# Other chunk sizes for the placement of edges in a graph network's sort stage

### What does this kernel compute?

```python
# layer 0, forward
w = relu(edge_attr @ fc0_w1 + fc0_b1) @ fc0_w2 + fc0_b2   # weights of every edge
x = node_attr[dst]
msg_s = einsum('ei,eij->ej', x, wa) * inv
msg_v = einsum('ei,eij,ec->ejc', x, wb, sh1) * inv
out = _seg_mean(concatenate([msg_s, msg_v]), src, N)      # mean over the edges of a node
# normalised, then a second convolution of the same kind with fc1, then layer 1:
m = silu(einsum('ei,ej,ijh->eh', node_features[col], edge_attr_e3nn, W_msg_tp) * norm_msg_tp)
agg = segment_sum(m @ W_msg_lin * norm_lin, row, num_segments=n_nodes)
```

### Which lines change?

The list of chunks is made in another way: 50, 100, 250, five of 500 and 225 columns in place of 250, 250, five of 500, 100 and 25. The steps, their operations and the number of chunks stay as they are.

```diff
-    even = C // STEP // 2 * 2 * STEP
-    chunks = [10 * STEP, 10 * STEP] + [min(20 * STEP, even - c) for c in range(20 * STEP, even, 20 * STEP)]
-    chunks += [C - even] if C > even else []
+    first = [2 * STEP, 4 * STEP, 10 * STEP]
+    chunks = first + [20 * STEP] * ((C - sum(first)) // (20 * STEP))
+    chunks += [C - sum(chunks)] if C > sum(chunks) else []
```

### Where does the old version spend its time?

How to read it: one execution, slowest core, us unless ns; L and a number is a source line. 1 busy time by engine, 2 the same in 40 slices (tenths; PEclk the granted TensorE clock), 3 DMA queues, 4 the chain that set the end, 5 groups by cost and what they waited for, 6 DMA issues and landing times. The chain is left out here.

```text
span 17808.2 us, 278833 instructions
## 1 busy us (share of the span) xinstructions
PE 12813.9 (72%) x66958; PEld 9647.9 (54%) x66958; DVE 9818.6 (55%) x20096; ACT 6540.2 (37%) x20075; POOL 12603.0 (71%) x13236
## 2 busy tenths in 40 slices
PE   5777777766899999999799999999963333333335
PEld 3555555554666666666466666666643333333332
DVE  7554444444566666666366666666634444444443
ACT  0222222222566666666366666666620000000000
POOL 3777777777777777777377777777737777777772
PEclk7555555555666666666666666666655555555555
DMA  1222222222333333333622222222262222222225
GB/s 62 81 84 86 86 86 86 86 86 77 54 53 53 52 53 53 53 53 53 84 50 50 49 50 50 50 50 50 50 65 61 61 61 61 61 61 61 61 60 50
DMA packets 2041412, 1109.15 MB, mean 62 GB/s; under 512 B 1738942, under 2 KB 1912400, under 8 KB 2037648
## 3 DMA queue, kind: packets, MB, share of 16 engines
q0 software_dynamic: 474288, 561.20, 16.2%
q1 hardware_dynamic: 1567044, 547.00, 14.2%
HBM read 755.67 MB, written 351.12 MB: 62 GB/s over the span
## 5 line engine op out<-in xcount | busy, mean ns | idle before, releaser
L982 POOL DMA_INDIRECT xs_c<-table,at_c x6656 | 6282.7, 944 | 2326.9 <-issue 1991.3
L1060 PE MATMUL ps<-w_part_c,hid_c 97*128 97x320 bf16 x19968 | 4657.5, 408 | 632.4 <-DVE prod_c L1107 602.2
L1316 POOL DMA_INDIRECT ys<-table,at x3328 | 3164.9, 951 | 1256.1 <-issue 898.1
L627 POOL DMA_INDIRECT rec_sorted<-rec,to x3125 | 3027.1, 969 | 1049.5 <-issue 945.1
L1060 PEld LDWEIGHTS ps<-w_part_c,hid_c 97*128 97x128 bf16 x19968 | 2495.5, 130 | 2195.1 <-DVE prod_c L1107 684.2
L1107 DVE TENSOR_TENSOR prod_c<-ps,xs_c 128x640 f32<-128x640 f32 x3328 | 2606.5, 820 | 1611.7 <-DMA xs_c<-table,at_c 1274.3
L1359 PE MATMUL ps<-msg,owns 128*128 128x16 f32 x6656 | 1558.9, 375 | 2680.6 <-ACT sums_sb L1343 2643.6
L1359 PEld LDWEIGHTS ps<-msg,owns 128*128 128x128 f32 x6656 | 1481.9, 328 | 2758.5 <-ACT sums_sb L1343 1392.1
L1072 PEld LDWEIGHTS ps<-msg_c,owns_c 128*128 128x128 f32 x13312 | 2362.7, 261 | 410.2 <-DVE msg_c L1122 124.5
L1115 DVE TENSOR_REDUCE msg_c<-prod_c 128x40 f32<-128x640 f32 (+1 forms) x3328 | 2555.5, 810 | 0.0
L1072 PE MATMUL ps<-msg_c,owns_c 128*128 128x29 f32 (+1 forms) x13312 | 2271.4, 314 | 145.6 <-DVE msg_c L1122 90.1
(11 more groups left out here) (230 smaller groups left out, 10477.8 us busy)
## 6 DMA issues: line engine op xcount, KB each, us to landing
recs_c<-rec_sorted SPq DMA_DIRECT2D x3328, 85.0 KB
xs_c<-table,at_c POOLq DMA_INDIRECT x6656
in<-in_ea SPq DMA_DIRECT2D x125, 600.0 KB
ys<-table,at POOLq DMA_INDIRECT x3328
rec_sorted<-rec,to POOLq DMA_INDIRECT x3125
part<-sums SPq DMA_DIRECT2D x16, 1664.0 KB
sums<-sums_c SPq DMA_DIRECT2D x832, 29.0 KB
part<-sums SPq DMA_DIRECT2D x8, 3016.0 KB
```

Of the source, the lines that this page charges most:

```text
L627: nc.gpsimd.indirect_dma_start(out=rec_rows, out_offset=bass.IndirectOffsetOnAxis(ap=to[:, s, k:k + 1], axis=0), in_=rec[:, s, k, :], in_o ...
L982: nc.gpsimd.indirect_dma_start(out=xs[:, slot, t, :], out_offset=None, in_=tab_d, in_offset=bass.IndirectOffsetOnAxis(ap=at[:, slot, t:t + ...
L1060: last = nc.tensor.matmul(ps[:, 2 + t, 0:320], hid[:, n[1] % 2, t, part // 2, :], w_part[:, part, :], start=(part == 0), stop=(part == 2))
L1316: nc.gpsimd.indirect_dma_start(out=ys[:, slot, t, :], out_offset=None, in_=tab_d, in_offset=bass.IndirectOffsetOnAxis(ap=at[:, slot, t:t + ...
```

### How long did it take before?

| what | before |
| --- | --- |
| time, median of 3 runs | 17800.72 us (17797.85 to 17809.66) |
| span of the profiled execution | 17808.2 us |
| busy: TensorE, VectorE | 12813.9 us (72%), 9818.6 us (55%) |
| busy: GpSimd, ScalarE | 12603.0 us (71%), 6540.2 us (37%) |
| scatter of records, GpSimd (line 627) | 3125 x 969 ns, 3027.1 us |

### Did it help?

Change in run time: +0.22%.

The changed kernel takes 17841.72 us (median of 13 runs, 17831.48 to 17849.66) against 17800.72 us before (13 runs, 17793.60 to 17809.66): 41 us more, a ratio of 1.0022 with a 95% interval of 1.0014 to 1.003. It is slower, by little, and in the direction and about by the size that was forecast.

The account below looks back on a forecast made before the run. The prediction took GpSimd's scatters to pace the sort stage, the only one affected. Losses of 58 and 56 us less gains of 26, 31 and 7 us made 50 us more: 17852 us, range 17815 to 17890 us.

Parts of the forecast that it names:

- What paces the stage: Sorting edges into records: GpSimd's scatters set the pace, 31.6 us for a step of 25, with no later slack to recover.
- The opening: Placements ahead of all steps: a hundred at 50 columns, 0.73 us instead of 0.99 us each, save about 26 us.
- The steps with fifty placements: First two steps: ten placements to a batch, 12.3 us a batch, 62 us a step, 58 us more than before together.
- The next four steps, with 25 placements of 250 columns each: Four steps behind the first two: five placements to a batch, about 9.4 us, 47 us a step, 56 us more together.
- The end: Four late steps before the last: each had lost 7.8 us to GpSimd's pace, so the change saves 31 us.
- The fewer early steps with ten placements: Early steps ran at 33.3 us with ten placements each; four of them run without their excess, saving about 7 us.
- strongest way to the other side: Early placements hide behind TensorE and ScalarE at 0.6 us each, so losses halve and the time stays at 17800 us.

### Why was the prediction right, and where its terms were off?

The main cause: the change starts with two steps that each carry fifty placements of the next chunk, and four that carry 25, in series with their batches. GpSimd, which sets the pace of this stage with 31.6 us for a step's 25 scatters, waits 90.8 us in the six steps after the first, against 8.5 us before. With the old start put back and an end without steps full of placements, the kernel took 17765.28 us; the new start therefore costs 76 us of the measured 17841.72 us, and the new end gives back 35 us. With the chunk of 50 columns alone left out, the kernel took 17785.83 us, so adding that chunk costs 56 us of the 76. The trace of the changed kernel splits the 81.4 us by which its seventh step starts late, against the 33.3 us that one of these steps took before, into about 48.6 us in the two steps with fifty placements, 54.6 us in the four with 25 and 3.7 us in the one behind them, less 25.4 us that the opening, the hundred placements ahead of all steps, became shorter. Less the 9.9 us that fewer steps with ten placements give back, that is 71.5 us by the trace, against the 76 us by the medians.

Point by point:

- **What paces the stage.** The forecast took GpSimd's scatters as the pace, with no slack in which a delay could be made good. That held: the last scatter starts 37.7 us later, and a kernel with two more steps of fifty placements had its last scatter at 4563.9 us, another 48.1 us later: a delay at the start is still there 4 ms on. The forecast's reason, that only two record buffers stand between, is not shown: the waits end with the records themselves, and no run had more buffers. The Trainium skill, in "Perfetto Trace Analysis", section Optimization Strategy, advises to look within one regime for the gaps on the engine that matters and for what ends them; the trace agrees, since six gaps on GpSimd, 90.8 us against 8.5 us before, stand behind the delay of 81.4 us, while its busy share over the whole span stayed at 71%.
- **The opening.** One hundred placements of 50 columns in place of 250 were to save 26 us, with 0.73 us for each. The last of them started at 375.1 us in place of 400.5 us, 25.4 us sooner. The 0.73 us came out, but the forecast shows no row behind it, only about 0.7 us for any narrow placement; inside a step the same placement took 0.56 us, so that it came out this closely is partly luck. All of the gain went into the first step: its first scatter came 58.7 us after that last placement, not 32.1 us, and so started at 433.8 us against 432.6 us.
- **The steps with fifty placements.** They were forecast at 62 us each, as five batches of 5.1 us and nine placements of 0.8 us, and at 58 us more than before for the two. The second took 55.3 us, with 11.07 us for a batch, which on the forecast's own count is (11.07 - 5.1) / 9 = 0.66 us for a placement. The first step lost 58.7 - 32.1 = 26.6 us and the second 55.3 - 33.3 = 22.0 us, 48.6 us in all. This is the term that was too large, by 9 us: the forecast set a placement of 100 columns above its 0.7 us for a narrow one, and it came out below. Counted over all placements of a batch it is 6.25 / 10 = 0.63 us, little more than the 0.58 us of one of 25 columns in the late steps of the kernel before, where five took from 4373.52 to 4376.43 us.
- **The next four steps, with 25 placements of 250 columns each.** Forecast 47 us each, measured (676.95 - 489.14) / 4 = 47.0 us. The first step behind them still waits 5.26 us, which the sum left out.
- **The end.** The four late steps with 25 placements of 25 columns made GpSimd wait, and these waits were to vanish for 31 us; they were 33.6 us, and none is left. The kernel with the old start and one last chunk of 125 columns starts its last scatter 35.8 us sooner than before.
- **The fewer early steps with ten placements.** Steps with ten placements are a little longer than GpSimd's pace, and the change leaves ten of them in place of twenty. That was to save 7 us and saved 9.9 us: before, the scatters of the steps from the eighth on waited 30.8 us, after 20.9 us.

So 81.4 - 9.9 - 33.6 = 37.9 us, where the trace shows 37.7 us, the medians 41 us and the forecast had 51 us. The forecast's strongest way to the other side, placements that cost only 0.6 us each and hide behind TensorE and ScalarE, was half true: those of 100 columns cost 0.63 us, but they do not hide. With TensorE's matmuls of a batch put ahead of that batch's placements the same chunks took 17780.13 us; in the order as it is, VectorE idles after its placements in every batch, by about 2.5 us in the steps with fifty and 25 placements; in the batches read of the kernel before, that wait is there too, with 2.5 to 2.8 us.

### What carries over to other kernels?

When work for later is spread over the steps of a pipeline, count how many pieces each step gets, and not only how much data: inside a step a piece cost 0.56 us at 50 columns, 0.63 us at 100 and, with five from 602.29 to 607.00 us in the changed kernel, 0.94 us at 250. So halving a small first chunk doubles the pieces in a step and saves little on each. Starting sooner was worth nothing here, since the first steps then ran slower than the engine that paces the stage; compare every step's length with that pace, at both ends of the list. And where two streams of work share engines, look at which is issued first on each: here a wait of about 2.5 us between them was paid once in every batch of the first steps.

### What was not expected of the hardware?

A placement of 50 columns took (375.06 - 302.3) / 99 = 0.73 us in the opening, where VectorE and TensorE run nothing but placements, and only about (51.3 / 5 - 2.16 - 2.54) / 10 = 0.56 us inside a step, in the kernel with two chunks of fifty. The last mask copy of the changed kernel's opening:

```profile
375.06 0.22 DVE L703 COPY_PREDICATED pos<-eq,ps 128x50 f32<-128x50 uint16 x1
```

All the mask copies of the changed kernel, and who waited for them, show one difference:

```profile
L703 DVE COPY_PREDICATED pos<-eq,ps x900: 210/701/723, 302.3 to 4185.6; 128x500 f32<-128x500 uint16 x100, 128x50 f32<-128x50 uint16 x20, 128x100 f32<-128x100 uint16 x20, 128x250 f32<-128x250 uint16 x20
...
  DVE eq L693: 14.1, 52
```

VectorE's compare waited 52 times, for 14.1 us, on its own copy before it, and 51 of these waits, 13.9 us, lie before 402 us, in the opening and the first batch. That is most of the difference of 100 x 0.17 us. Why the wait falls there and hardly in the steps was not tried.
